# One unit of lag for V's maximum, key conversion, scaling and upper halves in a context projection

**Profile.** The page is one execution under the profiler, slowest core; times in us unless marked ns, Lnnn a source line. Parts: engine busy times, 40 slices in busy tenths (PEclk is TensorE's granted clock), DMA queues, the critical chain, the costliest instruction groups (busy, mean ns, idle before and its releaser), DMA issues. The chain is left out here.

```text
span 2200.2 us, 38615 instructions
## 1 busy us (share of the span) xinstructions
PE 1855.1 (84%) x15222; PEld 978.9 (44%) x15222; DVE 1433.7 (65%) x2485; ACT 1065.7 (48%) x1525; POOL 921.4 (42%) x941
## 2 busy tenths in 40 slices
PE   7998888515988999999999999999998486788778
PEld 3576766412442333333333333333333375566544
DVE  1435666576998888888888888888611253556522
ACT  2253544450004666666566666666676153555411
POOL 1002444317104767677676676767777010000000
PEclk9999999857997999999999999999999665889979
DMA  5002333237441111111111112110010101634000
GB/s 198 1 1 72 98 93 102 84 49 139 121 117 23 29 41 46 28 39 46 31 37 46 40 27 46 41 26 25 28 41 25 55 1 52 220 121 146 31 1 9
DMA packets 101579, 130.66 MB, mean 59 GB/s; under 512 B 8815, under 2 KB 93107, under 8 KB 101044
## 3 DMA queue, kind: packets, MB, share of 16 engines
q1 hardware_dynamic: 100548, 126.85, 21.3%
q10 hardware_dynamic: 864, 1.51, 0.2%
HBM read 89.78 MB, written 38.55 MB: 58 GB/s over the span
## 5 line engine op out<-in xcount | busy, mean ns | idle before, releaser
L1260 ACT ACTIVATE c_expo<-c_ps 125x896 f32<-125x896 f32 x768 | 660.8, 915 | 530.1 <-PE c_ps L1044 529.7
L1147 DVE TENSOR_REDUCE c_top<-c_ps 128x1 f32<-128x500 f32 x1344 | 827.7, 671 | 121.2 <-PE c_ps L978 96.6
L959 POOL TENSOR_SCALAR c_probs<-c_expo 125x896 f16<-125x896 f32 x768 | 721.5, 939 | 416.2 <-ACT c_expo L1260 383.5
L1056 PE MATMUL c_ps<-c_expo,c_total 125*32 125x448 f32 x3072 | 369.6, 552 | 1.5 <-POOL c_probs L959 1.5
L978 PE MATMUL c_ps<-kx,c_qx 64*128 64x500 f16 x1152 | 305.4, 386 | 32.9 <-DVE c_qmixed L1137 16.6
L1044 PE MATMUL c_ps<-c_qx,kx 64*125 64x448 f16 x1536 | 269.9, 362 | 4.1 <-ACT c_expo L1260 3.9
L978 PEld LDWEIGHTS c_ps<-kx,c_qx 64*128 64x128 f16 x1152 | 76.2, 93 | 279.1 <-DVE c_top L1147 178.1
L521 PE MATMUL b_ps<-shared_w,b_ctx 128*125 128x256 f32 x768 | 183.3, 381 | 0.0
L1752 DVE TENSOR_SCALAR c_clipped<-c_ps 125x896 f32<-125x896 f32 x96 | 104.0, 1089 | 89.4 <-PE c_ps L1667 86.5
L521 PEld LDWEIGHTS b_ps<-shared_w,b_ctx 128*125 128x125 f32 x768 | 145.2, 189 | 24.1 <-issue 0.2
L1044 PEld LDWEIGHTS c_ps<-c_qx,kx 64*125 64x125 f16 x1536 | 122.7, 135 | 63.3 <-ACT c_expo L1260 24.8
(11 more groups left out here) (274 smaller groups left out, 2053.8 us busy)
## 6 DMA issues: line engine op xcount, KB each, us to landing
kx<-k_parts SPq DMA_DIRECT2D x192, 93.8 KB, 3.8
v<-c_sidev SPq DMA_DIRECT2D x48, 265.6 KB
c_v<-v SPq DMA_DIRECT2D x8, 1593.8 KB
b_ctx<-in_ctx_T SPq DMA_DIRECT2D x48, 250.0 KB, 3.3
k_parts<-b_parts SPq DMA_DIRECT2D x48, 250.0 KB, 2.6
c_siderows<-in_ctx_T SPq DMA_DIRECT2D x48, 250.0 KB, 5.4
k_T<-c_sidek SPq DMA_DIRECT2D x48, 250.0 KB
c_kT<-k_T SPq DMA_DIRECT2D x8, 1500.0 KB
```

The source lines that it names most:

```text
L959: nc.gpsimd.tensor_scalar(probs[:, n % SLOTS], expo[:, n % SLOTS], ROUND_AT, 1.0, ALU.add, ALU.mult).then_inc(s["rounded"], 1)
L1056: nc.tensor.matmul(ps[32 * g:32 * g + 32, 3, 0:TOKENS], total[:], expo[:, n % SLOTS, g % 2, :], start=(at == 0), stop=False, skip_group_ch ...
L1147: nc.vector.tensor_reduce(top[:, pair % 2, tile, at:at + 1], ring(n)[:, 0:BLOCK], AX.X, ALU.max)\
L1260: nc.scalar.activation(expo[:, n % SLOTS], ps[0:KP, 4 + 2 * (n % 2):6 + 2 * (n % 2), 0:TOKENS], ACT.Exp, scale=UNSCALE, bias=LN255).then_i ...
```

**Timings so far.**

| | us |
|---|---|
| median of 3 runs | 2202.51 |
| lowest and highest run | 2202.18, 2206.4 |
| profiled execution, its own time | 2201.95 |
| span of the profiled execution | 2200.2 |
| PE busy in the span | 1855.1 |
| DVE busy in the span | 1433.7 |

**Task.**

```python
kv = (cond @ Wkv + bkv).reshape(1, -1, 2, H, hd)
k, v = (kv[:, :, 0], kv[:, :, 1])
# per tensor: s = max(|x|) / 127, at least 1e-8; q = clip(round(x / s), -127, 127) * s
k = _fq_sym(k, axis=-1)
v = _fq_sym(v, axis=2)
```

**Modification.** V's reduction and running maximum, the conversion of key steps to floats and the multiplication by the scale are done one unit later than before, each behind work of the unit that has just been projected. On ACT `place` now stands ahead of `high`. The factor 16 that `to_float` applied is moved into the scale, and the integer conversion multiplies by 16 in a `scalar_tensor_tensor`. DVE's one counter `link` is split into `k_max`, `v_unit` and `k_inv`, and `k_read` becomes `v_seen`. Each stream gets a flush that does the last unit's lagging work.

DVE's step becomes: key maximum of u, V's reduction of u - 1, scale of u, inverse of u, running maximum with u - 1, integer steps of u. ACT's step becomes `keep_v(u)`, `to_float(u-1)`, `place(u-3)`, `high(u-1)`. POOL's step becomes `scale_back(u-1)`, `low(u-1)`.

```diff
+                def highest_value(r, u):
+                    first = r * (2 * IN_LOOP) + 2 * u
+                    wait_unit(dve, s["v_read"], r, u)
+                    wait_unit(dve, s["v_seen"], r, u, 1)
+                    nc.vector.tensor_reduce(v_unit[:], v_rows[:, bass.ds(first, 2), :].rearrange(
+                        "p t n -> p n t"), AX.X, ALU.max, apply_absolute_value=True).then_inc(s["v_unit"], 1)
+
+                def keep_highest(r, u):
+                    wait_unit(dve, s["v_unit"], r, u)
+                    nc.vector.tensor_tensor(v_max[:], v_max[:], v_unit[:], ALU.max).then_inc(s["v_seen"], 1)
+
+                def flush(r):
+                    behind(highest_value, r, 0, 1)
+                    behind(keep_highest, r, 0, 1)
+
                 def quantise(r, u):
...
-                                            ALU.max, apply_absolute_value=True).then_inc(s["link"], 1)
-                    wait_unit(dve, s["v_read"], r, u)
-                    nc.vector.tensor_reduce(v_unit[:], v_rows[:, bass.ds(first, 2), :].rearrange(
-                        "p t n -> p n t"), AX.X, ALU.max, apply_absolute_value=True)\
-                        .then_inc(s["link"], 1)
-                    dve.wait_ge(s["link"], 3 * n + 1)
+                                            ALU.max, apply_absolute_value=True).then_inc(s["k_max"], 1)
+                    behind(highest_value, r, u, 1)
+                    wait_unit(dve, s["k_max"], r, u)
                     wait_unit(dve, s["k_back"], r, u, 3)
-                    nc.vector.tensor_scalar(k_scale[:, u % 3, :], k_max[:, u % 2, :], 1.0 / 127.0, 1e-8,
-                                            ALU.mult, ALU.max).then_inc(s["k_scale"], 1)
-                    dve.wait_ge(s["link"], 3 * n + 2)
-                    wait_unit(dve, s["k_read"], r, u, 1)
-                    nc.vector.tensor_tensor(v_max[:], v_max[:], v_unit[:], ALU.max)\
-                        .then_inc(s["k_read"], 1)
+                    nc.vector.tensor_scalar(k_scale[:, u % 3, :], k_max[:, u % 2, :], SPLIT_SCALE / 127.0,
+                                            SPLIT_SCALE * 1e-8, ALU.mult, ALU.max).then_inc(s["k_scale"], 1)
                     wait_unit(dve, s["k_scale"], r, u)
-                    nc.vector.reciprocal(k_inv[:], k_scale[:, u % 3, :]).then_inc(s["link"], 1)
-                    dve.wait_ge(s["link"], 3 * n + 3)
+                    nc.vector.reciprocal(k_inv[:], k_scale[:, u % 3, :]).then_inc(s["k_inv"], 1)
+                    behind(keep_highest, r, u, 1)
+                    wait_unit(dve, s["k_inv"], r, u)
                     wait_unit(dve, s["k_float"], r, u, 2)
-                    nc.vector.tensor_tensor(
-                        k_steps[:, u % 2].rearrange("p j (h e) -> p j h e", e=HD), heads,
+                    nc.vector.scalar_tensor_tensor(
+                        k_steps[:, u % 2].rearrange("p j (h e) -> p j h e", e=HD), heads, SPLIT_SCALE,
                         bcast(k_inv[:].rearrange("p (j h) -> p j h", j=2).unsqueeze(3), [KP, 2, H, HD]),
-                        ALU.mult).then_inc(s["k_int"], 1)
+                        ALU.mult, ALU.mult).then_inc(s["k_int"], 1)
...
-                    nc.scalar.activation(k_back[:, u % 3], k_steps[:, u % 2], ACT.Copy, scale=SPLIT_SCALE)\
+                    nc.scalar.activation(k_back[:, u % 3], k_steps[:, u % 2], ACT.Copy)\
                         .then_inc(s["k_float"], 1)
...
                 def step(r, u):
                     keep_v(r, u)
+                    behind(to_float, r, u, 1)
+                    behind(place, r, u, 3)
                     behind(high, r, u, 1)
-                    to_float(r, u)
-                    behind(place, r, u, 3)
...
                 def step(r, u):
+                    behind(scale_back, r, u, 1)
                     behind(low, r, u, 1)
-                    scale_back(r, u)
 
                 def flush(r):
+                    behind(scale_back, r, 0, 1)
                     behind(low, r, 0, 1)
                 rounds(pool, step, flush)
-                pool.wait_ge(s["k_read"], UNITS)
+                pool.wait_ge(s["v_seen"], UNITS)
```

More of the change, by code:

```diff
@@ L440, in layer0_context @@
         ps = ctx.enter_context(nc.psum_tensor("b0_ps", [128, 8, 512], F32))
-        s = k.sems("b0", "ones l0 l1 l2 kv k_read v_read link k_scale k_int k_float k_back hi lo kT "
+        s = k.sems("b0", "ones l0 l1 l2 kv k_max v_unit v_seen v_read k_scale k_inv k_int k_float k_back hi lo kT "
                    "placed stored vlink vint vsteps vzero")
@@ L556, in quantise @@
+                def flush(r):
+                    behind(highest_value, r, 0, 1)
+                    behind(keep_highest, r, 0, 1)
                 def quantise(r, u):
-                    n = r * IN_LOOP + u
                     heads = ps[0:KP, 2 * (u % 3), :].rearrange("p (j h e) -> p j h e", j=2, e=HD)
-                    first = r * (2 * IN_LOOP) + 2 * u
                     wait_unit(dve, s["kv"], r, u)
                     nc.vector.tensor_reduce(k_max[:, u % 2, :].rearrange("p (j h) -> p j h", j=2), heads, AX.X,
-                                            ALU.max, apply_absolute_value=True).then_inc(s["link"], 1)
@@ L584, in _ @@
-                rounds(dve, quantise)
+                        ALU.mult, ALU.mult).then_inc(s["k_int"], 1)
+                rounds(dve, quantise, flush)
                 dve.wait_ge(s["vzero"], 2)
-                vlink = linker(dve, s["k_read"], UNITS)
+                vlink = linker(dve, s["v_seen"], UNITS)
                 vlink(nc.vector.tensor_scalar(k.v_scale[0:KP, :], v_all[:, 0, :], 1.0 / 127.0, 1e-8,
@@ L636, in flush @@
                         if u == 0:
+                            behind(to_float, r, u, 1)
+                        behind(place, r, u, 3)
+                        if u == 0:
                             behind(high, r, u, 1)
-                        behind(place, r, u, 3)
                 rounds(act, step, flush)
```

**Predicted.** The prediction took a ring of waits through DVE, ACT and POOL as the bound, 5.17 us a unit against PE's 4.336. The rate's 30.7 us and the last chain's 4.6 made 35.3 us less: 2167.2, range 2164 to 2180.

**Effect.** The kernel now needs 1.8% less time.

| | runs | median us | lowest, highest |
|---|---|---|---|
| before | 4 | 2203.15 | 2202.18, 2206.4 |
| changed | 4 | 2161.44 | 2157.52, 2167.67 |

The ratio is 0.9819 with an interval of 0.9803 to 0.9835: faster by 40 us, 36 to 43. The forecast was 2167.2 with a range from 2164 to 2180; the direction and the mechanism came as told, the time lies 2.6 us under the range. The medians lie 41.7 us apart. The profiled execution of the changed kernel took 2167.67 us, the longest of the four, with a span of 2165.9.

The account below looks back on a forecast made before the run.

Parts of the forecast that it names:

- The bound before: In the loop PE took 5.17 us a unit against 4.336 running free; the order of waits among DVE, ACT, POOL set it.
- The ring of 5.23 us: One loop unit: integer steps, `to_float`, `place`, `keep_v`, `high`, `low`, the scale held until POOL is done, next steps: 5.23 us.
- The walk: One unit of the new order with old durations: integer steps 2.98 us after `keep_v` starts; DVE, ACT and POOL wait for PE.
- the race between the scale and `scale_back`: In each unit DVE's scale comes just after POOL's `scale_back` begins and is held to 2.27 us; if it wins, 1.0 us earlier.
- the last chain: After the last unit, `to_float` through `low` to POOL's maximum over the partitions: 4.6 us less, no longer starting with a backlog.
- The rival built on it: V's running maximum on DVE comes second to POOL's `low`: 4.8 us a unit, 4.85 with the edge, about 2188 us; chance 0.06.
- PE's loop costs more: PE in the hardware loop loses up to 0.34 us in each of 36 units: 11 us less gain, 2178 us; chance 0.08.
- the edges: The hardware loop's 6 edges on PE add 0.34 us each at most, 0 to 2.0 in all; the middle, 1.0, was taken.
- The unchanged ring: DVE's scale falls behind POOL's `low`, so a unit takes 5.20 us, as long as today: 2203 us; chance 0.06.
- the clock: PE without pauses in the loop isn't given its full clock; at 0.75 a unit takes 5.78 us, 2226 us; chance 0.04.
- The sum: The projection gives 35.3 us: 30.7 from PE's rate and 4.6 at its end; median 2167.2 us.

Follow-up runs that it names:

- e2_v_only: Against the kernel before, only V's maximum runs one unit behind; ACT and POOL keep the order of before. Median 2164.74 us, ratio 0.9826.

**Why the prediction was right, and where it was wrong.**

- *The bound before.* Right. The ring of 5.23 us was real: whichever of three links is taken out of it (V's reduction, the conversion and scaling by their lag, placing), PE's 4.336 us come out.
- *The walk.* Right in its order and in what waits; the race between the scale and `scale_back` came out the other way, and the running maximum was held in the scale's place, by `scale_back` and not by `low`. The integer steps start 0.42 us earlier than forecast, which counts only in the last chain.
- *The Trainium skill's rule.* The page "SBUF — State Buffer", section "Who interferes with whom", says that an instruction with two SBUF inputs and a GpSimd instruction that reads SBUF exclude each other and that the first to issue holds the port. The trace agrees: the running maximum takes 0.95 us where it issues behind `scale_back` and 0.36 where it is alone. In one unit of e2_v_only `low` and the maximum start within 0.05 us (304.05 and 304.10), too close to tell who issued first. The rival built on it did not happen: the maximum issues 1.40 us ahead of `low` (305.22 against 306.62) and is over before `low` starts.
- *PE's loop costs more.* It costs nothing, and not the 1.0 us that the sum took for the edges either: the transposes stand 4.33 to 4.34 us apart across all six.
- *The unchanged ring; the clock.* Neither came: no idle time on PE that another engine ended inside the loop, and 1.00 in every stretch of it.
- *The sum.* Right to 1.2 us: 36.5 measured, 35.3 forecast. Of the 1.2 us between them, 1.0 are the edges and the rest is the last chain (4.86 saved, 4.6 forecast).
- *What failed* is the step from the sum to the median and the range, "with 2 us for the scatter of runs at the upper end and 1 at the lower". It took 1 us for a scatter whose standard deviation, in 14 runs of the changed kernel, is 3.4 (2156.72 to 2167.67), and it held the median of three runs, 2202.51, for the time of a kernel whose medians in four sets lie between 2199.23 and 2203.15. From the forecast, 2167.2, to the measured 2161.44 are 5.76 us: 1.24 come from the sum, 4.52 lie outside the projection. The profile doesn't show these 4.52: in the profiled execution the rest of the span is 2.2 us longer than before. Where the projection gave 36.5 us, the medians fell by 41.7 in the runs of the result, but by 38.0 and 38.1 in the two later sets. So most of the excess did not come again; scatter is the likely cause and not a shown one, and what is left over the projection stays open. A low end about 6 us under the forecast would have held the time. The mechanism was right, and the size of the stage's gain to 4%; the range was too narrow.

**What to carry to other kernels.**

Where engines wait for each other in turn and none is full, add up the links of the ring from one start to the next, and compare with the period of an engine that runs free somewhere in the trace. Here the two were 0.89 us apart (5.23 and 4.34). Each of three links, of which placing alone is worth 0.88, gave all the difference when it was taken out, and a second one gave nothing more. A link much shorter than the difference was not tried. Judge such a change by its stage in one profile, which repeats here to 0.3 us, before judging it by whole runs that scatter by 11. Then look at once for what the new bound does that another engine has room for.

**What was not expected of the hardware.**

- A DVE instruction that POOL holds up shows as busy, not idle: a scale of 32 elements a partition lasts 0.17 us or 1.02, a running maximum 0.36 or 0.95. V's reduction, with 512 elements, lasts 0.69 beside either of POOL's instructions.
- Six edges of a hardware loop on PE cost nothing in all where PE waits for no other engine, while the same edge showed 0.34 us when PE had just been waiting.
- In two stretches of the cross-attention PE's granted clock dips for short pieces (0.93 and 0.91 over 20 us) in one execution and stays at 1.00 in two others, without a change in the program.
